# New instruction orders on all five engines and new bank tables in a fused cross-attention and FFN kernel

## The diff under test

The same instructions with the same operands are issued in other orders on all five engines, in the prologue, in `iteration(t)` and in the epilogue; some waits between them move with the orders. The bank tables are new throughout. Nothing is added to or taken from the work. The diff is cut to: parts of the tables, the VectorE epilogue around block 7's row maxima, a part of TensorE's `iteration(t)`, and two parts of TensorE's epilogue (the stretch from `turn_max(6)`, and the one around `turn_max(7)`).

```diff
+            + [(((1, 0), (2, 7), (4, 7), (0, 3)), ((4, 0), (2, 7), (5, 2), (4, 2)))]
+            + [(((3, 5), (0, 5), (4, 7), (0, 3)), ((2, 5), (2, 7), (5, 2), (4, 2)))] * 4
+            + [(((3, 5), (0, 5), (3, 2), (7, 5)), ((2, 5), (3, 7), (2, 7), (5, 0)))]
...
         )
         maxs_banks = [[[[banks[n] for n in pair] for pair in half] for half in rows] for rows in maxs_rows]
-        score_bank = banks_of([(1, 3, 4, 2, 4, 2, 5, 1, 4, 7, 5, 3, 7, 1, 7, 4)] + [(5, 0, 2, 5, 0, 2, 2, 7, 4, 7, 5,
-                              3, 7, 1, 7, 4)] * 4 + [(5, 0, 2, 5, 0, 2, 2, 7, 7, 0, 1, 4, 3, 3, 4, 2)] + [(4, 4, 6, 5,
-                              2, 2, 5, 5, 1, 7, 5, 6, 7, 1, 7, 7)] + [(2, 5, 2, 1, 6, 4, 7, 4, 7, 2, 0, 0, 7, 6, 7,
...
+                normalise(5, 0)
+                row_max(7, 0, 0, 0)
                 add_hidden(4, 0)
+                row_max(7, 0, 0, 1)
                 add_hidden(4, 1)
-                row_max(7, 0, 0, 0)
+                row_max(7, 1, 0, 0)
                 add_hidden(4, 2)
-                row_max(7, 0, 0, 1)
+                normalise(5, 1)
                 add_hidden(4, 3)
-                row_max(7, 1, 0, 0)
+                row_max(7, 1, 0, 1)
                 add_hidden(4, 4)
-                row_max(7, 1, 0, 1)
+                normalise(5, 2)
                 add_hidden(4, 5)
-                row_max(7, 0, 1, 0)
+                row_max(7, 1, 1, 0)
                 add_hidden(4, 6)
-                row_max(7, 0, 1, 1)
                 add_hidden(4, 7)
-                row_max(7, 1, 1, 0)
+                row_max(7, 1, 1, 1)
                 add_hidden(4, 8)
                 add_hidden(4, 9)
+                normalise(5, 3)
                 add_hidden(4, 10)
-                row_max(7, 1, 1, 1)
+                row_max(7, 0, 1, 0)
                 add_hidden(4, 11)
-                row_max(7, 1, 2, 0)
                 add_hidden(4, 12)
-                row_max(7, 1, 2, 1)
                 add_hidden(4, 13)
                 add_hidden(4, 14)
                 add_hidden(4, 15)
-                normalise(5, 0)
-                row_max(7, 0, 2, 0)
                 g_low(4)
-                normalise(5, 1)
-                row_max(7, 0, 2, 1)
+                row_max(7, 0, 1, 1)
                 residual2(4, 0)
                 residual2(4, 2)
                 residual2(4, 1)
                 residual2(4, 3)
-                normalise(5, 2)
-                normalise(5, 3)
+                row_max(7, 1, 2, 0)
+                row_max(7, 1, 2, 1)
+                row_max(7, 0, 2, 0)
+                row_max(7, 0, 2, 1)
+                row_max(7, 0, 3, 0)
+                residual1(5, 0)
                 row_max(7, 1, 3, 0)
...
+                turn_z1(t + 2, 3)
                 pe.wait_ge(zt_lo_done, t * 4 + 11)
                 project_q(t + 2, 2, 0)
-                pe.wait_ge(u_done, t * 4 + 9)
-                turn_q(t + 1, 2)
-                pe.wait_ge(att_done, t * 4 - 3)
-                spread(t - 1, 1)
-                pe.wait_ge(mx_done[0], t * 8 + 9)
+                pe.wait_ge(qf_done, t * 4 + 7)
                 turn_q(t + 1, 3)
+                pe.wait_ge(mx_done[0], t * 8 + 11)
+                spread(t - 1, 2)
+                pe.wait_ge(att_done, t * 4 - 2)
+                scores(t, 0)
                 project_q(t + 2, 2, 1)
+                pe.wait_ge(u_done, t * 4 + 10)
+                scores(t, 1)
...
                 turn_max(6)
-                pe.wait_ge(mx_done[1], 55)
+                spread(5, 0)
+                pe.wait_ge(mx_done[1], 56)
                 pe.wait_ge(rstd_moved, 5)
                 max_scores(7, 0, 0)
-                pe.wait_ge(z2t_done, 20)
+                pe.wait_ge(qf_done, 29)
+                spread(5, 1)
+                pe.wait_ge(rden_both_done, 6)
+                pe.wait_ge(mxt_done, 7)
+                max_scores(7, 1, 0)
+                turn_q(7, 1)
+                pe.wait_ge(att_done, 21)
+                spread(5, 2)
                 pe.wait_ge(mx_done[0], 57)
-                max_scores(7, 1, 0)
-                pe.wait_ge(mx_done[1], 56)
-                turn_q(7, 2)
+                scores(6, 0)
                 pe.wait_ge(mx_done[1], 57)
                 pe.wait_ge(mx_done[0], 58)
+                max_scores(7, 1, 1)
+                pe.wait_ge(att_done, 22)
+                turn_q(7, 2)
+                pe.wait_ge(att_done, 23)
+                turn_q(7, 3)
+                pe.wait_ge(qf_done, 30)
+                spread(5, 3)
+                pe.wait_ge(mx_done[1], 58)
+                scores(6, 1)
+                pe.wait_ge(qf_done, 31)
+                scores(6, 2)
+                pe.wait_ge(exp_done, 97)
+                scores(6, 3)
+                pe.wait_ge(mx_done[1], 60)
                 max_scores(7, 0, 1)
-                pe.wait_ge(qf_done, 30)
+                pe.wait_ge(exp_done, 98)
+                pe.wait_ge(exp_done, 99)
+                values(6, 0)
+                pe.wait_ge(att_done, 24)
+                scores(6, 4)
                 pe.wait_ge(mx_done[0], 59)
-                max_scores(7, 1, 1)
-                pe.wait_ge(mxt_done, 7)
-                scores(6, 0)
...
                 values(6, 5)
-                pe.wait_ge(exp_done, 108)
+                pe.wait_ge(mx_done[0], 62)
+                project_o(5, 0, 0)
+                pe.wait_ge(att_moved, 26)
+                max_scores(7, 0, 3)
+                project_o(5, 0, 1)
+                pe.wait_ge(exp_done, 109)
+                project_o(5, 1, 0)
+                pe.wait_ge(mx_done[0], 63)
+                pe.wait_ge(att_moved, 27)
+                max_scores(7, 1, 3)
+                project_o(5, 1, 1)
+                pe.wait_ge(mx_done[1], 63)
+                project_o(5, 2, 0)
+                turn_z2(5, 0)
+                project_o(5, 2, 1)
+                pe.wait_ge(z2t_done, 21)
+                project_o(5, 3, 0)
+                turn_max(7)
+                pe.wait_ge(x1_done, 22)
+                scores(6, 13)
+                scores(6, 14)
+                project_o(5, 3, 1)
+                pe.wait_ge(exp_done, 110)
+                scores(6, 15)
+                pe.wait_ge(mxt_done, 8)
+                turn_z2(5, 1)
+                pe.wait_ge(x1_done, 23)
+                turn_z2(5, 2)
...
-                scores(6, 15)
-                project_o(5, 1, 1)
-                pe.wait_ge(mx_done[0], 64)
-                project_o(5, 2, 0)
-                turn_max(7)
-                project_o(5, 2, 1)
-                pe.wait_ge(x1_done, 21)
-                project_o(5, 3, 0)
-                pe.wait_ge(x1_done, 23)
-                turn_z2(5, 0)
-                project_o(5, 3, 1)
-                pe.wait_ge(att_moved, 27)
-                scores(7, 0)
-                turn_z2(5, 1)
-                scores(7, 1)
-                pe.wait_ge(mxt_done, 8)
-                turn_z2(5, 2)
-                pe.wait_ge(exp_done, 112)
-                turn_z2(5, 3)
-                pe.wait_ge(x1_done, 24)
                 values(6, 6)
                 values(6, 7)
-                pe.wait_ge(exp_done, 113)
+                pe.wait_ge(z2t_done, 22)
+                scores(7, 0)
+                pe.wait_ge(z2t_done, 23)
+                scores(7, 1)
+                pe.wait_ge(x1_done, 24)
                 scores(7, 2)
-                pe.wait_ge(z2t_done, 23)
+                pe.wait_ge(exp_done, 112)
+                spread_rstd(5)
+                pe.wait_ge(z2t_done, 24)
+                project_s(5)
+                pe.wait_ge(rden_both_done, 7)
```

More of the change, by code:

```diff
@@ L1032, in iteration @@
                     add_hidden(t - 3, 1)
-                row_max(t - 1, 1, 3, 1)
+                if t >= 2:
+                    rden_split(t - 2)
                 if t >= 3:
@@ L1229, in epilogue @@
                 residual1(5, 1)
+                stats2(5, 1)
+                row_max(7, 1, 3, 1)
                 residual1(5, 2)
-                stats2(5, 1)
                 stats2(5, 2)
@@ L1959, in epilogue @@
                 z2_move(7, 3)
+                hidden(6, 13)
+                guess2(7)
                 hidden(6, 15)
-                guess2(7)
                 move_rstd(7)
@@ L2237, in prologue @@
+                pe.wait_ge(mx_done[0], 7)
+                max_scores(0, 1, 3)
+                project_q(2, 0, 1)
+                pe.wait_ge(mx_done[1], 6)
+                turn_z1(2, 2)
+                pe.wait_ge(zt_lo_done, 10)
+                turn_q(1, 0)
+                turn_z1(2, 3)
+                pe.wait_ge(mx_done[1], 7)
+                turn_q(1, 1)
+                pe.wait_ge(mx_done[1], 8)
+                turn_max(0)
                 pe.wait_ge(mx_done[0], 8)
-                max_scores(0, 1, 3)
@@ L2251, in prologue @@
+                turn_q(1, 2)
+                pe.wait_ge(u_done, 9)
+                pe.wait_ge(mxt_done, 1)
+                max_scores(1, 0, 1)
+                pe.wait_ge(mx_done[0], 10)
```

(154 more changed lines are left out.)

1063 lines of the change are left out of this document (488 added, 575 removed).

## The program it belongs to

```python
def xattn(h, ctx):                    # 16 heads of 32
    q, k, v = heads(h @ Wq), heads(ctx @ Wk), heads(ctx @ Wv)
    q, k = layernorm(q, gq, bq), layernorm(k, gk, bk)     # per head
    attn = softmax(einsum('bhqd,bhkd->bhqk', q, k) / sqrt(32))
    return merge(einsum('bhqk,bhkd->bhqd', attn, v)) @ Wo

def ffn(h):                           # 64 units, each with 16 inner ones
    s = h @ Win + bin_
    g = einsum('btmh,mh->btm', relu(s[..., None] * W1 + b1), W2) + b2
    return g @ Wout + bout

x = x + xattn(layernorm(x), ctx)
x = x + ffn(layernorm(x))
```

## The kernel as it stood

| | before |
|---|---|
| median of 3 runs | 468.31 us (466.9 to 468.89) |
| the profiled execution's own time | 467.24 us |
| its span in the profile | 465.4 us |
| TensorE busy | 430.0 us, 92% |
| VectorE busy | 329.5 us, 71% |
| ScalarE busy | 326.2 us, 70% |
| GpSimd busy | 247.7 us, 53% |
| mean granted TensorE clock | 0.967 |

### One profiled run, no edit

The page is one execution under the profiler, slowest core; times in us unless marked ns, Lnnn a source line. Parts: engine busy times, 40 slices in busy tenths (PEclk is TensorE's granted clock), DMA queues, the critical chain, the costliest instruction groups (busy, mean ns, idle before and its releaser), DMA issues.

```text
span 465.4 us, 7733 instructions
## 1 busy us (share of the span) xinstructions
PE 430.0 (92%) x2328; PEld 281.7 (61%) x2328; DVE 329.5 (71%) x646; ACT 326.2 (70%) x623; POOL 247.7 (53%) x330
## 2 busy tenths in 40 slices
PE   4899999999999999999999999999969988999933
PEld 2565877385677648673868467765744563367712
DVE  4886886576469966798479956875788445654986
ACT  2869759978659973998399965985397619863650
POOL 4549987266454654567454735545463405154970
PEclk9999999999999999999999999999997999699976
DMA  8454994853932284519541683039500781070004
GB/s 293 151 181 105 211 226 106 191 142 68 223 90 71 63 241 111 120 44 228 156 113 51 169 215 70 4 78 250 115 15 1 218 201 38 23 249 2 1 1 180
DMA packets 25289, 58.34 MB, mean 125 GB/s; under 512 B 5920, under 2 KB 6432, under 8 KB 22176
## 3 DMA queue, kind: packets, MB, share of 16 engines
q1 hardware_dynamic: 24992, 57.58, 47.4%
q10 hardware_dynamic: 256, 0.26, 0.2%
HBM read 22.18 MB, written 8.39 MB: 66 GB/s over the span
## 4 chain that ended last, share of the span: by engine, by line
PE 76%; DVE 5%; ACT 5%; issue 4%; SPq 4%; DMA 2%; POOL 1%; POOLq 0%; DVEq 0%; ACTq 0%
PE bank L1988 34%; PE bank L2084 11%; PE bank L1994 8%; PE bank L2072 7%; PE bank L2051 6%; PE bank L2152 3%; PE bank L2087 3%; DVE bank L922 2%; PE bank L2137 2%; PE bank L2096 2%; ACT hid L1502 1%; DMA q_stack<-mxt 1%; ACT prob L1420 1%; PE bank L2059 1%; DMA xin<-in_x_dram 1%
## 5 line engine op out<-in xcount | busy, mean ns | idle before, releaser
L838 DVE TENSOR_REDUCE mx<-bank 128x4 f32<-128x512 f32 x128 | 84.4, 684 | 43.7 <-PE bank L2051 43.7
L1420 ACT ACTIVATE prob<-bank 128x512 f32<-128x512 f32 x128 | 72.4, 596 | 39.9 <-PE bank L2072 35.8
L2084 PE MATMUL bank<-prob,v_kv 128*32 128x512 f32 x256 | 68.1, 630 | 0.6 <-ACT prob L1420 0.3
L2087 PE MATMUL bank<-prob,den_sel 128*32 128x512 f32 x256 | 67.7, 630 | 0.0
L568 POOL TENSOR_TENSOR qt_lo<-u,qt_hi 128x512 fp32r<-128x512 f32 x32 | 41.3, 1292 | 47.4 <-ACT u L1397 47.3
L1502 ACT ACTIVATE hid<-s_in,b_col,w_col 128x256 f32<-128x256 f32 x118 | 63.0, 597 | 1.8 <-DVE s_in L891 1.4
L922 DVE SCALAR_TENSOR_TENSOR bank<-hid,w_col,bank 128x256 f32<-128x256 f32 x120 | 57.9, 483 | 7.9 <-ACT hid L1502 0.9
L1988 PE MATMUL bank<-wq_hi,zt_hi 128*128 128x512 f32 x128 | 53.3, 417 | 2.4 <-DVE zt_lo L825 2.4
L2072 PE MATMUL bank<-q_stack,k_stack 97*128 97x512 f32 x128 | 49.8, 448 | 3.9 <-DMA q_stack<-mxt 1.7
L1988 PE MATMUL bank<-wq_lo,zt_hi 128*128 128x512 f32 x128 | 50.5, 395 | 0.0
L1988 PE MATMUL bank<-wq_hi,zt_lo 128*128 128x512 f32 x128 | 50.5, 394 | 0.0
(11 more groups left out here) (171 smaller groups left out, 902.1 us busy)
## 6 DMA issues: line engine op xcount, KB each, us to landing
q_stack<-qt_hi SPq DMA_DIRECT2D x64, 256.0 KB, 4.5
xin<-in_x_dram SPq DMA_DIRECT2D x36, 256.0 KB, 3.8
q_stack<-qt_lo SPq DMA_DIRECT2D x32, 256.0 KB, 4.4
x<-in_x_dram SPq DMA_DIRECT2D x28, 256.0 KB, 4.3
out_dram<-x SPq DMA_DIRECT2D x28, 256.0 KB, 2.3
att<-in_L_xattn_Wk_dram SPq DMA_DIRECT2D x1, 1024.0 KB, 6.5
x<-in_L_xattn_Wq_dram SPq DMA_DIRECT2D x4, 256.0 KB, 7.1
hid<-in_L_xattn_Wv_dram SPq DMA_DIRECT2D x1, 1024.0 KB, 9.6
```

The source lines that it names most:

```text
L838: dve.tensor_reduce(mx[:, j, :].rearrange("p (g i) -> p i g", g=G)[:, 2 * half + r, :], maxs_banks[T][half][j][r][:, :].rearrange("p (g n) ...
L1420: act.activation(prob[:, h % PR, :], score_bank[t][h][:, :], ACT.Exp, scale=SCALE).then_inc(exp_done, 1)
L2084: pe.matmul(at_bank[t][c][rows(n), :], v_kv[kv_of(t)][:, n * HD:(n + 1) * HD], prob[:, n % PR, :], start=True, stop=True)
L2087: ins = pe.matmul(den_bank[t][rows(n + 2), :], den_sel[:, c, :], prob[:, n % PR, :], start=c == 0, stop=c == C - 1)
```

## A guess before measuring

TensorE was taken to set the time. From 468.3 us, 5.5 us (half of 11 us in two holes) came off, with 0 for steady blocks and the end: 463.0 us, between 457.5 and 469.5.

## Measured

The edit saved 1.0% of the run time.

The changed kernel takes 463.42 us (median of 13 runs, 462.17 to 465.68) against 467.24 us before (13 runs on the same chips, 465.67 to 471.09). The ratio is 0.9899, with a 95% interval from 0.9874 to 0.9924: about 1% faster, 3.8 us by the medians and 4.7 us by the ratio.

The account below looks back on a forecast made before the run.

Parts of the forecast that it names:

- two holes in the last blocks: Around 345 to 355 us and 390 to 400 us TensorE idles and its clock falls to 0.50; 5.5 us less was forecast.
- Steady blocks: TensorE busy 49.71 and 49.91 of 50 us; new order counted 0, risk a few tenths of a us per block.
- Half of 11 us from filling the two holes: Last three blocks: 11 us of idle and clock loss, half taken as gain, 5.5 us, since VectorE and ScalarE keep their work.
- The 4.8 us that the prediction counted: TensorE's idle time in both holes of the last blocks: 2.30 and 0.63 us, then 1.47 and 0.41 us.
- 6.2 us of clock: Full-speed time lost to the lowered clock in both holes: 0.45 and 2.5 us, then 0.75 and 2.5 us.
- first hole: Around 345 to 355 us: TensorE idle 2.30 and 0.63 us, VectorE nearly full; the new order was to fill it.
- `scores(6, ..)` among the `max_scores(7, ..)`: Last blocks: `scores(6, ..)` placed where TensorE waited for VectorE's row maxima, said to fill the first hole; within the 5.5 us.
- The very end: `project_y` waits 4.6 and 4.5 us for VectorE and keeps its chain of hidden sums; gain 0.
- The way to the other side: `scores(7, 0)` wait grows from 1.7 to some 5 us, clock drop 2.5 us, steady blocks lose 0.3 each: about 471 us.

## Looking back

### Why the prediction was right in its total and wrong in its parts

The prediction said 463.0 us with a range from 457.5 to 469.5; 463.42 us was measured. Its sum was one term, 5.5 us from two holes in the last blocks (stretches, some 10 us each, in which TensorE idles and its clock falls to half), and zeros for all else. The total came out near by luck. (Each kernel was profiled twice: the first and the second pair of profiles below.)

**Steady blocks, said to be worth 0: a miss.** The argument was that TensorE is busy for 49.9 of 50 us and keeps its instructions. But the busy time of the same instructions hangs on their order. The kernel enters and leaves a group of `values` matmuls (32 columns wide, plain float32) at a cost: one group more costs about 0.34 us. The changed order makes calls 2 and 3 of a block's eight neighbours, so it has five groups per steady block instead of six. The period of these blocks, between the ends of `project_o(0)` and `project_o(4)`, falls from 49.78 to 49.44 us, 1.43 us over four blocks. With that pair alone taken apart in the changed kernel the period went to 49.98 us and the time from 463.42 to 465.71 us; around the pair 0.36 us of switch and 0.23 us of a new wait came in per block. The pair alone does not bring the gain, though. Made neighbours in the kernel before, in two ways, it made that kernel slower (ratios 1.0037 and 1.0065): beside the 0.34 us saved, 0.58 and 0.76 us per block came in, of which 0.65 and 0.47 us are seen as waits around `scores`. The rest of the new order, which keeps work in front of those waits, is as needed as the pair.

**Half of 11 us from filling the two holes: too large, and for another reason than said.** Between the ends of `project_o(4)` and `project_o(6)`, where both holes lie, the changed kernel is 1.8 us shorter in the first pair of profiles and 2.2 us in a second pair. Of this 0.9 us is TensorE work that the new order does outside these ends, so 0.9 to 1.3 us is left. The idle time that was to be filled was not: TensorE idles 8.98 us there before and 9.86 us after. (The 4.8 us that the prediction counted left out the edges of the holes, and so did its 6.2 us of clock: 17.07 us at half clock cost up to 8.5 us.) In the first hole the trace put only 1.7 us of TensorE's 5.05 us of idle time on row maxima of VectorE. Ahead of later `scores` of block 7 new waits of 1.19 and 2.10 us for VectorE came in. The clock's part, 6.2 of the 11 us, was counted as if an order could take it out. Two profiles of the kernel before had 6.83 and 10.24 us at half clock in its two holes, then 10.24 and 3.41 us; the changed kernel had 6.83 and 6.83, then 3.41 and 3.41. It had less in both pairs, and whether its order has a part in that is open. From the end of `project_o(4)` to that of `project_o(5)` the clock hardly counts: the changed order takes 45.11 to 45.14 us there with 6.83, 3.41 or 0 us at half clock. The hole in it ends when the chain of VectorE's sums over the hidden units of block 4 (`add_hidden`) is through, and a faster TensorE only idles longer: 4.63, 5.50 and 6.60 us. From there to the end of `project_o(6)` the clock does count: 43.20 us with 6.83 us at half clock, 42.11 us with 3.41. With 3.41 us at half clock in either order the new one is 0.3 to 0.9 us shorter there, over five profiles.

**`scores(6, ..)` among the `max_scores(7, ..)`: the right place, the wrong reason.** It was said to give TensorE work in the hole. But TensorE's idle time in the first hole stayed about the same, 5.05 us before and 4.63 us after (4.62 and 5.50 in the second pair). What the runs show of the place is that ScalarE waits without it. Counted from the end of `project_o(4)`, `scores(6, 0)` starts at 11.1 us instead of 14.7 to 15.1. Moved back to 15.4 us in the changed kernel, it made the stretch to the end of `project_o(5)` 3.7 us longer, and ScalarE's wait for `scores` grew from 2.9 to 7.2 us; TensorE's idle time and its time at half clock grew as well. Moved up by 2.1 to 2.5 us in the kernel before, it changed nothing beyond what two runs differ by. The orders of TensorE and ScalarE fit each other there, and one of them moved alone shows a need, not the gain. Which of the other moves in these blocks bring the gain was not tried: VectorE's order, which puts a part of block 7's row maxima later, is a rival that is left.

**The very end, said to be worth 0: right.** From the end of `project_o(7)` to the end of the span it takes 26.4 us before and 26.5 us after, with `project_y` waiting 5.5 and 5.1 us for VectorE in the changed kernel.

**The way to the other side, a longer wait of `scores(7, 0)` behind block 6's scores: did not come.** It waits 0.96 and 1.24 us in the two profiles of the changed kernel and 1.74 and 0.99 us in those of the kernel before, though five calls of `project_o` no longer stand between. The values and transposes that took their place were enough.

The main cause, then: TensorE does the same matmuls in fewer groups of `values`, 40 instead of 48 in the whole kernel, and each group costs about 0.34 us. The eight together are worth 2.7 us, an estimate from that cost, of the 3.5 us by which the profiled span fell (465.4 to 461.9 us). Runs show it for the four steady blocks alone, where one group fewer each brings 1.43 us. Three more lie ahead of the end of `project_o(0)`, where the gain was 0.3 us in one pair of profiles and 1.5 us in the other, with 0.5 us more work done there; no run tried that part. What the last blocks gave beyond their one group less is 0.6 to 1.0 us, mixed with the draws of the clock, and its cause stays open. The forecast gain was 5.3 us (468.31 to 463.0) and the measured one 3.8 us by the medians, 4.7 us by the ratio: it came out near because a term taken too large by 3.7 us (5.5 against 1.8 between the same ends) stood in for two left at zero that brought 1.8 us (the steady blocks and the start), and because more runs of the kernel before put its median at 467.24 instead of 468.31 us.

### What to carry to other kernels

A TensorE that is busy all the time is not a fixed sum: count how often its order changes between kinds of matmul, and price each change from the starts in the trace. Before moving a call next to its like, look at which waits its old place had covered; here that cost more than the saving. A hole of TensorE in a stretch that other engines set is worth what it lets them start earlier, not its own idle time. Half clock inside such a stretch may cost nothing, and in another stretch of the same kernel 3.4 us of it came with 1.1 us. And when two orders are compared at marks, count the work between the marks: here 0.9 of 1.8 us had only moved across them.

### What the runs showed of the hardware

- A group of `values` matmuls (four 32-column results, float32) among full-width float32r matmuls costs about 0.34 us: some 0.10 us in the matmul ahead (0.33 instead of 0.23 us to the next start), 0.10 us in the one behind, and 0.14 us because two lone calls last 1.99 us and two neighbours 1.85. The Trainium skill, "TensorEngine Tiling (Array Packing)", section "Restrictions", says that column tiling switches off the fast weight load. No run here tells whether that, the data type or the change itself is what costs.
- The granted clock fell to 1.2 GHz in the last blocks of the changed kernel at 345.9 us. TensorE had been idle for 0.35 us from 336.6 us on and for 1.62 us from 342.1 us on, and was idle for 1.44 us from 345.4 us on. The Trainium skill, "TensorE: Matmul & The Clock Gate", section "A second HAM failure mode: psum-queue depth-cycling", tells of a kernel in which frequent short idles between groups of matmuls make the clock go up and down; the trace agrees so far that it fell after idles of which none was longer than 1.62 us.
- The time at half clock in the same hole of the same kernel was 6.83 us in one profile and 10.24 us in another, and 10.24 and 3.41 us in the other hole: a price put on it from one profile is a draw, not a constant.
- What half clock costs depends on the stretch. Between the ends of `project_o(4)` and `project_o(5)` the changed order takes 45.11 to 45.14 us with 0, 3.41 or 6.83 us of it; between those of `project_o(5)` and `project_o(6)` it takes 42.11 us with 3.41 us and 43.20 us with 6.83 us.
